# A new static order and new lags for the same instructions of a delta-rule and mixture-of-experts block

### What does this kernel compute?

```python
k = short_conv(x @ Wk.T + bk, conv_k); q = ...; v = silu(...)
beta = sigmoid(x @ Wbeta.T + bbeta)
k = k / (norm(k) + 1e-6); q = q / (norm(q) + 1e-6)
# per chunk, W_t and W_avg carried from chunk to chunk:
T  = tril(Bi @ KiT, k=-1)
Ui = inv(eye + T) @ (Vi - Bi @ W_t)
W_new = W_t + KiT @ Ui
O_i = Qi @ W_avg * a + Qi @ W_t * c + T_mat * (Qi @ KiT) @ Ui
...
x = x + rmsnorm(o) @ Wout.T + bout
x = x + sum_e w_e * down_e(silu(gate_e(ln(x))) * up_e(ln(x))) + shared(ln(x))
```

### Which lines change?

All 167 items of a step get new places; no item is added or removed, and nothing outside the table changes. The first place goes from 35 to 5, the last from 548 to 511, so lags still run from 0 to 3.

```diff
 PLACES = dict(
-        solve=(141, 147, 155, 157, 158, 161, 167, 170, 173, 176, 177, 182, 186, 187, 188, 192, 195, 198, 199, 201,
-        203, 207, 208, 210, 215, 219, 220, 222, 224, 226),
-        usum=(236, 243, 287, 335),
-        S=(225, 252, 286, 336),
-        u1=(234, 254, 290, 338),
-        ffn=(394, 398, 402, 408, 416, 417, 422, 423, 425, 426, 433, 437, 440, 442, 443, 448, 450, 451, 452, 455, 459,
-        462, 464, 467, 468, 469, 473, 480, 483, 487, 493, 497, 499, 506, 512, 514, 517, 519, 524, 528, 531, 538, 539,
-        545, 548),
-        rep=(239, 261, 305, 341),
-        stage=(175, 191, 248, 327),
-        O=(245, 278, 318, 346),
-        osquare=(348,),
-        osum=(351,),
-        onorm=(356,),
-        w1=(238, 263, 296, 360),
-        oT=(363,),
-        xout=(367,),
-        ln1=(35,),
-        xn1=(39,),
-        carry=(42,),
-        keys=(212, 240, 260, 329),
-        prep=(46, 49, 51, 61, 70, 86, 104, 107, 127, 131, 137, 142, 148, 150, 152, 154),
-        ln2=(384,),
-        xn2=(388,),
-        Z=(247, 277, 307, 390),
-        u0=(229, 244, 272, 331),
-        conv=(63, 66, 75, 79),
-        w0=(232, 251, 282, 333),
-        inverse=(90,),
-        mix=(95,),
-        cross=(97, 98, 100, 101, 102, 112, 113, 122, 124, 126, 136, 143, 144, 145, 156),
-        route=(466,),
+        ffn=(356, 361, 366, 374, 380, 381, 384, 385, 388, 390, 397, 401, 404, 407, 408, 409, 410, 413, 414, 416, 420,
+        422, 424, 428, 429, 432, 438, 444, 447, 453, 462, 463, 466, 473, 475, 478, 479, 486, 488, 491, 493, 499, 501,
+        508, 511),
+        solve=(105, 111, 115, 123, 124, 125, 127, 130, 135, 136, 137, 138, 140, 142, 146, 148, 150, 153, 156, 158,
+        161, 162, 163, 166, 168, 169, 171, 173, 176, 179),
+        xout=(337,),
+        ln1=(5,),
+        carry=(8,),
+        xn1=(11,),
+        ln2=(347,),
+        u0=(181, 205, 235, 279),
+        Z=(210, 239, 267, 349),
+        w0=(183, 212, 251, 284),
+        xn2=(351,),
+        prep=(18, 23, 26, 29, 37, 48, 65, 69, 87, 92, 101, 106, 108, 114, 118, 120),
+        u1=(186, 216, 256, 298),
+        usum=(187, 201, 248, 293),
+        stage=(188, 197, 208, 289),
+        keys=(134, 191, 219, 264),
+        w1=(192, 224, 270, 316),
+        S=(195, 211, 260, 300),
+        rep=(198, 229, 274, 310),
+        conv=(33, 35, 39, 42),
+        O=(203, 238, 283, 314),
+        inverse=(53,),
+        mix=(55,),
+        cross=(58, 59, 60, 61, 64, 66, 77, 78, 83, 85, 96, 99, 102, 109, 121),
+        route=(425,),
+        osquare=(318,),
+        osum=(322,),
+        onorm=(327,),
+        oT=(331,),
 )
```

### What does the profiler show before the change?

How to read it: one execution, slowest core, us unless ns; L and a number is a source line. 1 busy time by engine, 2 the same in 40 slices (tenths; PEclk the granted TensorE clock), 3 DMA queues, 4 the chain that set the end, 5 groups by cost and what they waited for, 6 DMA issues and landing times.

```text
span 1580.5 us, 44148 instructions
## 1 busy us (share of the span) xinstructions
PE 1351.2 (85%) x16560; PEld 1026.4 (65%) x16560; DVE 1201.0 (76%) x2201; ACT 716.4 (45%) x1637; POOL 903.2 (57%) x1396
## 2 busy tenths in 40 slices
PE   2447698998979898998989899898989989898987
PEld 1134467676766767766676778567676767667776
DVE  4574879798797979779797978869797887977532
ACT  3122244555454554545445454535445454544354
POOL 0507457564656767455675746457575646567333
PEclk9997698999989999999989999899989999898989
DMA  3000000000000000000000000000000000000000
GB/s 144 0 8 1 1 2 9 7 2 15 2 15 2 15 2 2 15 4 15 2 15 2 2 16 2 15 4 15 2 6 11 2 15 2 8 2 8 2 8 7
DMA packets 5408, 16.26 MB, mean 10 GB/s; under 512 B 576, under 2 KB 576, under 8 KB 4800
## 3 DMA queue, kind: packets, MB, share of 16 engines
q1 hardware_dynamic: 5184, 13.28, 2.3%
HBM read 9.09 MB, written 4.19 MB: 8 GB/s over the span
## 4 chain that ended last, share of the span: by engine, by line
PE 63%; DVE 19%; issue 11%; ACT 4%; POOL 2%; DMA 1%; DVEq 0%; ACTq 0%; SPq 0%; POOLq 0%
PE ps_f L394 8%; PE ps_prep L433 8%; PE ps_f L395 7%; PE ps_f L396 7%; DVE X L887 6%; PE ps_b L450 4%; PE ps_b L492 4%; DVE tmp L885 3%; PE ps_f L564 3%; DVE cv L850 3%; PE ps_f L565 3%; PE ps_a L467 2%; PE ps_w L477 2%; PE ps_a L462 2%; PE ps_prep L394 2%
## 5 line engine op out<-in xcount | busy, mean ns | idle before, releaser
L994 DVE TENSOR_TENSOR hid<-silu,ps_f 128x512 f32<-128x512 f32 x240 | 163.7, 682 | 135.8 <-PE ps_f L396 106.2
L394 PE MATMUL ps_f<-x2T_high,w_low 128*128 128x512 f32 (+1 forms) x496 | 254.1, 512 | 3.6 <-issue 1.8
L1108 POOL TENSOR_TENSOR UF<-Uh 128x128 f32<-128x128 f32 x64 | 45.9, 718 | 333.9 <-ACT Uh L680 333.9
L885 DVE TENSOR_TENSOR tmp<-G,X 128x960 f32<-128x960 f32 (+14 forms) x240 | 216.6, 903 | 24.6 <-POOL G L1083 13.2
L887 DVE TENSOR_TENSOR X<-X,tmp 128x960 f32<-128x960 f32 (+14 forms) x240 | 219.5, 915 | 3.1
L727 ACT ACTIVATE wsum<-ps_f,mixw 128x128 f32<-128x128 f32 x576 | 163.9, 370 | 107.2 <-PE ps_f L565 86.4
L733 ACT ACTIVATE silu<-ps_f 128x512 f32<-128x512 f32 x240 | 142.8, 595 | 143.3 <-PE ps_f L396 99.9
L564 PE MATMUL ps_f<-w_all,hid 128*128 128x128 f32 x1024 | 202.4, 279 | 0.9 <-DVE hid L994 0.9
L565 PE MATMUL ps_f<-w_all,hid 128*128 128x128 f32 x1024 | 198.9, 276 | 0.0
L395 PE MATMUL ps_f<-x2T_low,w_high 128*128 128x512 f32 (+1 forms) x496 | 197.9, 399 | 0.0
L396 PE MATMUL ps_f<-x2T_high,w_high 128*128 128x512 f32 (+1 forms) x496 | 197.7, 399 | 0.0
(11 more groups left out here) (130 smaller groups left out, 2726.7 us busy)
## 6 DMA issues: line engine op xcount, KB each, us to landing
xin<-in_x SPq DMA_DIRECT2D x16, 256.0 KB, 2.7
out_y<-x SPq DMA_DIRECT2D x16, 256.0 KB, 2.1
hid<-in_split SPq DMA_DIRECT2D x1, 1925.0 KB, 12.8
w_all<-in_weights SPq DMA_DIRECT2D x1, 1352.5 KB, 8.6
c_all<-in_consts SPq DMA_DIRECT2D x1, 1243.0 KB, 5.6
hid<-in_split SPq DMA_DIRECT2D x1, 256.0 KB, 5.8
```

What stands on the lines that cost most here:

```text
L394: pe.matmul(o, lhs[1], rhs[0], start=True, stop=False)
L885: solve_chain.step(dve.tensor_tensor(tmp[:, :, :, 0:m], over(Ts, 1, 2), over(Xu[:, :, :, s], 3, m), ALU.mult))
L994: dve.tensor_tensor(hid[:, k, :], silu[:, k % 2, :], bank[:, :], ALU.mult).then_inc(ffn_dve, 1)
```

### How long did it take before?

| | before |
|---|---|
| median of three runs | 1581.49 us |
| profiled execution, its own time | 1582.61 us |
| span of that profile | 1580.5 us |
| PE busy (TensorE matmul) | 1351.2 us, 85% |
| DVE busy (VectorE) | 1201.0 us, 76% |
| POOL busy (GpSimd) | 903.2 us, 57% |
| ACT busy (ScalarE) | 716.4 us, 45% |
| TensorE granted clock, mean | 0.935 |
| the chain that ended last | PE 63%, DVE 19%, issue 11%, ACT 4%, POOL 2% |
| first projection of two successive steps, on that chain | at 813.57 and 904.14 us |

### What did the forecast say?

TensorE (PE) was taken to set most of a step's length, its 82 us of work unchanged. Fifteen steps at 1.7 us saved gave 1581 - 15 x 1.7 = 1556 us, between 1505 and 1602 us 8 times in 10.

### Faster or slower?

The edit cost 0.6% of the run time.

With the new order the kernel takes 1589.87 us, the median of four runs (1589.16 to 1590.79), beside 1580.18 us before: a ratio of 1.006, with a 95% interval of 1.0043 to 1.0078. It became slower by 0.6%. (The kernel before had a fourth run by then, which took its median from 1581.49 to 1580.18 us.)

The account below looks back on a forecast made before the run.

Parts of the forecast that it names:

- some 82 us of work in a step: TensorE is busy 82.19 us of a 90 us window covering one step; nothing is removed, so this work remains.
- short of work in one stretch: From 884 to 904 us TensorE has 15.36 us of work, 4.6 us missing, while VectorE and GpSimd are nearly full.
- VectorE's operations are stretched beside GpSimd's: In the 884 to 904 us stretch, VectorE additions of 576 and 320 columns take 1.71 and 1.40 us beside GpSimd's additions.
- the projection would wait less: The next step's first projection waits for VectorE's xT_low at 903.41 us; the whole solve moves ahead of xT, making it earlier.
- less stretched DVE work and an earlier xT: Gain at the end of the recurrence and next projection: 1 to 2.5 us a step, about 1.7 on average.
- the addition of 320 columns: VectorE addition before the next projection, read as taking 1.40 us, as long as GpSimd's addition beside it.
- The rival: TensorE waits in the recurrence for GpSimd's crowded stages, losing 2 us a step, about 1611 us; slower by over 0.2%: 0.30.

### Why was the prediction wrong?

The forecast was a gain of 1.6%; the kernel became 0.6% slower, 1589.87 us beside 1580.18.

**The main cause.** The new order puts the head of a step's recurrence on TensorE directly behind VectorE's tail (the residual, the end of the solve and the statistics of two LayerNorms), where the old order had put the next step's projection behind much of the same tail. In eleven steps TensorE's waits for the projection's input fell from 51.0 us to none, while it came to wait 31.1 us for the last operation of the solve and 12.3 us for Uh (ScalarE's copy of the new values, held up by a square root for the second LayerNorm), and 27.3 us instead of 14.6 for the norms behind the convolution. All idle time of TensorE in those 1000 us rose from 93.0 to 102.0 us, and the step from 90.83 to 91.87 us. With the second LayerNorm alone (and the three feed-forward items that follow it) moved behind the head of the recurrence, the wait for Uh fell to 1.2 us, the idle time to 94.1 us and the time to 1577.74 us, a ratio to the old order of 0.999 (0.9978 to 1.0003): that move was worth all that the new order had lost. Delaying the last operation of the solve instead, behind the second LayerNorm's statistics, lengthened the wait for it by 2.0 us a step and the kernel to 1611.17 us.

**What was right.** That TensorE has some 82 us of work in a step and is short of work in one stretch: 82.19 us in 90 before, 82.39 us in 91 after. That VectorE's operations are stretched beside GpSimd's, and less so in the new order: VectorE's busy time fell from 1201.0 to 1130.1 us. That the projection would wait less: its waits for xn and xT_low went from 51.0 us to none.

**The step that failed.** The prediction said that 1 to 2.5 us a step, 1.7 on average, would come back "from less stretched DVE work and an earlier xT" (DVE is VectorE, xT the transposed input of the projection); the step became 1.0 us longer. It priced the wait that the old trace showed at the projection, and put the wait for the end of the solve itself, and for the Uh behind it, at nothing without a reason; they measured 2.8 and 1.1 us a step (31.1 and 12.3 us in eleven). But it had seen that the whole solve now comes ahead of xT, and had not asked what TensorE does directly behind the solve. By their places in the loop body (place modulo 167) the first new values and state stand at 14 and 16 (places 181 and 183), ahead of the transposition of the next step's input at 18, and the second new values at 19 (186), ahead of the first projection at 23. They need the solve's last item at 12 (179), which stands behind the first LayerNorm at 5 and 11; and ScalarE's root for the second LayerNorm at 13 (347) stands ahead of its Uh at 14. Each engine takes its instructions in the order written, so the 4.4 us a step that VectorE saved (70.9 / 16) shortened no step and went into its idle time. One reading of the old trace was loose besides: the addition of 320 columns took 1.40 us, not as long as the bias addition beside it (1.09 us), but until 0.35 us behind its end.

**The rival.** The prediction's way to the slower side was GpSimd's stages, crowded together where the recurrence needs them, at 2 us a step and 1611 us. The sign was right, the price was not, and it is not the main cause. The work it put at about 19 us took 16.0 us (from 910.57 to 937.04 us, with pauses), and TensorE waited 6.8 us for the staged queries in eleven steps, 0.6 us a step. That is no small part of a step that grew by 1.0 us, so its size alone does not rule it out. But with the second LayerNorm moved this wait grew to 11.6 us, and the time still went back to that of the old order. With the first two stages put back among the combines (GpSimd's sums of the experts' outputs) the wait went away, and the kernel took 1608.17 us, 18 us more. The chain of waits ran through GpSimd for 20% of the span after, and 2% before; with the second LayerNorm moved, at the old order's time, it was 20% again. So that share named an engine that was passed through, not the one whose order cost the time.

**A first theory of the cause that fell short.** Moving the end of the solve ahead of the first LayerNorm cut the wait for it from 31.1 to 11.7 us, and yet the kernel took 1611.34 us: the wait for Uh rose from 12.3 to 46.7 us, since the root ahead of it still waited for the same work of VectorE, now 8.1 us long instead of 6.5; one addition in it took 1.06 us beside GpSimd's bias addition where it had taken 0.30. With the second LayerNorm moved as well the time was 1587.84 us.

**What stays open.** What the lessened contention is worth by itself: putting two stages back cost 18 us, but with a granted clock of 0.92 instead of 0.95 in it, and the two were not told apart. Why the clock fell in that order is not shown. The longer wait for the norms (12.7 us in eleven steps) was not tested; in the new order the convolution that they need begins on VectorE behind its masked copy for the first chunk's outputs, and in the old order it began ahead of it. How much of the 12.1 us belongs to the second LayerNorm and how much to the three feed-forward items that moved with it was not told apart. Nor was it tried to give TensorE other work for the 2.8 us in which it still waits for the solve in each step.

### What carries over to other kernels?

When an order changes, a wait that the old trace shows at one instruction is a wait for an engine's tail; ask which instruction of the busy engine now stands directly behind that tail, on every in-order engine in between, and price that wait before counting the old one as a gain. Less busy time on an engine with idle time is no gain until the instruction that waits for it moves earlier. A small operation of a side engine (here a square root of 0.30 us) that waits for others can hold up a critical copy placed behind it.

### What did the runs show of the hardware?

An addition of two tensors on VectorE that began beside an operation of GpSimd ended shortly behind it, as if it had waited for the rest of that operation, rather than being slowed in proportion: a solve addition of 128 columns took 0.30 us alone, and 1.06 us (911.98 to 913.04) where GpSimd's bias addition ran from 911.74 to 912.88, so it ended 0.16 us behind it. In the old order additions of 320 and 576 columns ended 0.35 and 0.62 us behind the GpSimd operations that had begun ahead of them (901.13 and 900.78 us; 887.88 and 887.26 us): what was left of them then grew with their size. The statistics, with one input, took 0.86 us beside the same bias addition (901.06 us in the new order), and 0.86 us also where they lay behind it (913.56 us in the run with the end of the solve first). One input alone does not exempt an operation: the first LayerNorm's scaling took 1.12 us in the new order and 2.33 us beside GpSimd's work, with two stages put back; why, no run here shows. The Trainium skill, "SBUF — State Buffer", section "SBUF: two separate sides", says that the pair of ports that these two engines share is an exclusive lock held for the full instruction, and that it binds a VectorE operation with two SBUF inputs against a GpSimd operation that reads SBUF; the trace agrees for the additions, with the numbers above.

Less idle time did not mean less time where the granted clock fell: the new order with the second LayerNorm moved and the end of the solve ahead of the first left TensorE idle for 89.4 us of 1000, the least of all, and took 1587.84 us; its granted clock was 0.92 and its busy time 1363.2 us. With the second LayerNorm moved alone they were 94.1 us, 1577.74 us, 0.95 and 1349.9 us.

ScalarE ran Uh only behind a root that waited for VectorE, though the product that Uh copies had been issued 1.4 us before (905.24 to 906.61 us, with Uh at 906.81). The Trainium skill, "PSUM — Partial Sum Buffer", section "Engine vs sequencer instructions", calls ScalarE's queue strict FIFO; the trace agrees, with 1.25 us of TensorE's wait for it in that step.
